# Two PSUM banks in turn for the row scores through the whole odd step of a fused attention and expert kernel

**Profiler page.** One profiled execution on the slowest core, in us unless ns is written; L12 is line 12 of the kernel. 1 busy time (PEld: TensorE's weight loads), 2 busy tenths in 40 slices (PEclk: granted clock), 3 DMA queues, 4 the chain that ended last, 5 costly groups with the idle time before them and its releaser, 6 DMA issues. The chain is left out here.

```text
span 1443.9 us, 25392 instructions
## 1 busy us (share of the span) xinstructions
PE 1313.3 (91%) x6528; PEld 889.2 (62%) x6528; DVE 976.9 (68%) x2327; ACT 706.5 (49%) x1186; POOL 735.1 (51%) x774
## 2 busy tenths in 40 slices
PE   6886999779999999999899999989999999999855
PEld 4664777436666666666566666656666666666533
DVE  6786678556777676677567767766676677667433
ACT  3545555335555554555455555544544555555411
POOL 1344222236655665555466656664665555655624
PEclk9998999869999999999999999999999999999977
DMA  5776321123333332332233333232322333222235
GB/s 181 211 209 188 94 64 59 60 75 111 85 90 99 102 89 83 113 97 84 77 95 106 89 99 101 79 102 85 104 88 82 110 94 87 91 87 73 73 131 198
DMA packets 108428, 149.60 MB, mean 104 GB/s; under 512 B 18880, under 2 KB 56896, under 8 KB 107136
## 3 DMA queue, kind: packets, MB, share of 16 engines
q1 hardware_dynamic: 107136, 143.80, 33.4%
q0 software_dynamic: 1152, 4.19, 0.7%
HBM read 109.40 MB, written 38.14 MB: 102 GB/s over the span
## 5 line engine op out<-in xcount | busy, mean ns | idle before, releaser
L1303 POOL TENSOR_TENSOR h<-h,scalar_rep 128x512 f32<-128x512 f32 (+1 forms) x128 | 165.2, 1291 | 402.3 <-DVE h L1119 346.4
L1198 ACT ACTIVATE prob<-score_ps 128x512 f32<-128x512 f32 x256 | 152.7, 597 | 361.4 <-PE score_ps L1396 359.7
L1058 DVE CUSTOM_DVE_ANT_0 max_ps<-max_ps,causal_bf 128x128 f32<-128x128 f32 (+3 forms) x419 | 213.0, 508 | 126.7 <-PE max_ps L1381 124.0
L84 PE MATMUL expert_gu<-x_hi,expert_w 128*128 128x512 f32 x384 | 189.2, 493 | 7.2 <-issue 7.2
L1263 POOL TENSOR_TENSOR eh_lo<-h,eh_hi 128x512 fp32r<-128x512 f32 (+1 forms) x128 | 161.2, 1279 | 16.2 <-ACT eh_hi L1154 13.2
L85 PE MATMUL expert_gu<-x_lo,expert_w 128*128 128x512 f32 x384 | 153.8, 401 | 0.0
L86 PE MATMUL expert_gu<-x_hi,expert_w 128*128 128x512 f32 x384 | 153.4, 399 | 0.0
L1381 PE MATMUL max_ps<-k_stack,q_stack 96*128 96x128 bf16 (+3 forms) x419 | 133.6, 319 | 18.2 <-DVE row_max L1058 13.4
L1381 PEld LDWEIGHTS max_ps<-k_stack,q_stack 96*128 96x128 bf16 x419 | 40.8, 97 | 148.7 <-DVE row_max L1058 82.4
L1396 PE MATMUL score_ps<-q_stack,k_stack 99*128 99x512 bf16 (+3 forms) x512 | 123.9, 303 | 5.7 <-ACT prob L1201 2.7
L84 PE MATMUL expert_out<-eh_hi,expert_w 128*128 128x512 f32 x256 | 110.4, 431 | 2.9 <-DVE eh_lo L1022 1.5
(11 more groups left out here) (191 smaller groups left out, 3160.5 us busy)
## 6 DMA issues: line engine op xcount, KB each, us to landing
soft_rep<-sw_scr SPq DMA_DIRECT2D x128, 128.0 KB
scalar_rep<-sw_scr SPq DMA_DIRECT2D x64, 256.0 KB, 3.6
qk_scr<-qk_split SPq DMA_DIRECT2D x64, 192.0 KB, 2.7
v_scr<-v_tok SPq DMA_DIRECT2D x8, 1024.0 KB, 3.9
v_stack<-v_scr SPq DMA_DIRECT2D x32, 256.0 KB, 3.2
y_scr<-low SPq DMA_DIRECT2D x32, 256.0 KB, 2.1
q_stack<-qk_scr SPq DMA_DIRECT2D x64, 96.0 KB
k_stack<-qk_scr SPq DMA_DIRECT2D x64, 96.0 KB
```

Of the source, the lines that this page charges most:

```text
L84: nc.tensor.matmul(out, w_hi, x_hi, start=start, stop=False)
L1058: nc.vector.tensor_tensor_reduce(out=bank[:, 0:wd], in0=bank[:, 0:wd], in1=g["causal_bf"][:, TT - wd:TT], scale=1.0, scalar=NEG, op0=ALU.a ...
L1198: nc.scalar.activation(o, s_ps[:], ACT.Exp, scale=SCALE).then_inc(exped, 1)
L1303: nc.gpsimd.tensor_tensor(h[c][rows], h[c][rows], srep[rows], ALU.mult).then_inc(scaled, 1)
```

**Old kernel.**

- median of 3 runs: 1448.73 us (1447.08 to 1458.76)
- profiled execution: 1445.6 us, span 1443.9 us
- mean granted TensorE clock: 0.967
- TensorE busy: 1313.3 us (91%)
- VectorE busy: 976.9 us (68%)
- GpSimd busy: 735.1 us (51%)
- ScalarE busy: 706.5 us (49%)
- row scores into max_ps: 419 matmuls, 133.6 us
- masked maxima of max_ps: 419, 213.0 us

**Computes.**

```python
xn = _layernorm(x)
# attention
scores = jnp.einsum('bhtd,bhsd->bhts', q, k) * scale
probs  = jax.nn.softmax(scores + causal, axis=-1)
y = jnp.einsum('bhts,bhsd->bhtd', probs, v)      # then y @ Wo + bo
# experts f = 0..7, w = softmax over the expert's 8 entries of the routing
xe   = xn + w @ muW.T
gate = silu(fused_linear(xe, gW, gqa, gqb, gs, w))
up   = fused_linear(xe, uW, uqa, uqb, us, w)
out += scalar_f * fused_linear(gate * up, dW, dqa, dqb, ds, w)
# fused_linear: x @ W.T + scale * sum_k w_k * (x @ qa_k.T @ qb_k.T)
x + attention(xn) + (experts(xn) + shared_expert(xn))
```

**Change tried.** In steps 1, 5 and 7 of each expert, slots L2, LR and O1 took max_ps each and waited for the maximum just before; now they take y_ps, max_ps and y_ps and wait for the maximum before that one. In step 3 the same holds for L2, LR and O1, and its other slots are as they were. The even steps are unchanged. The same function gives TensorE the bank and the count, and VectorE the bank.

```diff
         def bank_of(t, at):
 
-            if t == 3:
-
-                return (y_ps if at == "x2a" else ma_ps), (2 if at in ("x2a", "x2b") else 1)
             if t % 2 == 1:
-                return (y_ps if at in ("x1a", "x2a") else ma_ps), (2 if at in ("x1a", "x1b", "x2a", "x2b") else 1)
+                late = t == 3 and at in ("x1a", "x1b")
+                return (y_ps if at in ("x1a", "x2a", "L2", "O1") and not late else ma_ps), (1 if at == "x0b" or late else 2)
             return (s_ps if at == "x2a" else ma_ps), (2 if at in ("x2a", "x2b") else 1)
```

**After the run.** Change in run time: -0.95%.

The kernel after takes 1435.47 us (median of 6 runs, 1432.61 to 1436.92) against 1448.32 us for the kernel before in the same comparison: ratio 0.9905, 95% interval 0.9879 to 0.9932, so about 1% faster. The profiled execution took 1434.47 us, its span is 1432.8 us (before: 1443.9 us), and the mean granted clock 0.970 (before: 0.967).

The account below looks back on a forecast made before the run. TensorE was taken to set the pace. 31 odd steps x 0.26 = 8 us gained, less some 1 us at x0b and at loop boundaries, led to 1441.5 us, range 1434 to 1448.

Parts of the forecast that it names:

- O1: Last score slot of odd steps: load waits 0.53 to 0.54 us; with y_ps about 0.26 us a step goes, 8 us.
- The loop's end: Loop boundaries: part of a loss of some 1 us, counted together with the first score slot of even steps.
- What the first slot of an even step (x0b) gives back: Maximum ready near 740.4, TensorE there near 740.35, so nearly all is kept; loss some 1 us, loop boundaries included.
- L2 and LR: Odd-step slots after the low-rank products: loads wait only 0.27 and 0.28 us, so a second bank buys nothing.
- a few us: Steps in which VectorE has more work may add this much gain, outside the 8 us sum.
- The fear that denser matmuls would lower the clock: One 36 us slice at 0.6, not 0.97, adds about 14 us: 1463 us; slower by over 1% got 0.03.

**Why the prediction was right, and which of its steps were wrong.**

The time forecast was 1441.5 us with a range of 1434 to 1448, and 1435.47 us was measured. The direction and the first place, the last score slot of an odd step, were right; three steps were wrong. Two of them nearly cancelled, which is luck, and the third, a gain at the loop's end, brought the time to within 1.5 us of the range's lower end.

**The outcome's main causes.** Between the first and the last row score of the expert steps TensorE's stream is 15.1 us shorter (the medians fell by 12.9 us). 8.2 us is a wait for VectorE in the last score slot (O1) of 31 odd steps. 6.8 us is the loop: at its two jumps back, the idle of the weight loads fell from 4.00 and 3.78 us to 2.44 and 1.68 us, with fewer slow matmuls behind it. 3.7 us is another wait for VectorE, in slot L2 of step 5 of seven experts. 4.7 us was given back behind the first score slot (x0b) of the even steps. 1.6 us lies in the first step and is not the change's (below). The terms overlap by half a microsecond, since the slow matmuls behind a jump back lie behind that first slot too.

**O1: right.** The prediction took 0.26 us a step from the difference between a load that waits 0.53 us for a maximum and the ordinary 0.27 us. The way from the slot ahead to O1 fell from 1.83 to 1.56 us, 8.2 us in sum. With O1 alone changed the kernel took 1438.62 us, 0.9922 of before (0.9895 to 0.9949), and with O1 alone put back 1445.47 us, 0.9994 of before (0.9964 to 1.0025): this slot is most of the gain, the loop's part included. (In that comparison the kernel before took 1450.41 us.)

**The loop's end: wrong, and the largest miss.** The prediction counted the boundaries of the loop as a small loss, a part of 1 us. They gave 6.8 us in this pair of traces, and 4.7 us when the kernel after is set against the same kernel with O1 put back in step 7 alone. Here a wait cost more than its own length where it was the last one ahead of a jump back. While O1 of step 7 is held, TensorE's sequencer seems not to reach the jump (inferred from the packets' times): the 16 KB instruction packet of the next pass starts 1.0 to 1.3 us after O1 (six cases in three kernels with the wait); without the wait it starts 0.8 to 1.4 us ahead of O1 (eight cases in four kernels without). TensorE restarts 2.6 to 3.5 us after that start in all of them. With O1 changed in step 7 alone, the kernel took 1440.06 us, 0.9929 of before (0.9906 to 0.9952), though the slot waits only 7 x 0.27 = 1.9 us there, and its trace is 7.1 us shorter between the first and the last score; the full change with O1 put back in step 7 alone took 1442.08 us, 0.9938 of before (0.9908 to 0.9969), and its idles were 3.61 and 3.89 us. The 4.00 us of idle marked issue stood in the trace before, just behind an O1 that waited 0.54 us, with a 16 KB instruction packet in it; the question what the engine waits for there could have been asked of it. The Trainium skill, page "Runtime: NRT & Kernel Launch", section "Instruction fetch mechanics", says that instructions are refilled in 16 KiB blocks and that a taken branch to a target outside the two-page window forces a fetch ahead of further execution. The trace agrees: 16 KB packets on q8, and 1.4 to 4.2 us of idle at each jump back, whichever kernel.

**The clock behind the loop's end.** A long idle cost again behind itself. Before, the granted clock fell to the lower level, 1.2 GHz (0.50), behind the idle of 4 us; after, behind the idle of 2.44 us, it was low for less time, 0.71 and 0.72 of full speed in two stretches of 3 us. These are the windows behind the first jump back, before and after (window, us, busy time and instructions of PE, PEld, DVE, ACT and POOL, granted clock, DMA share, GB/s):

```profile
703.00:706.00 3.00, 1.31 (x3) 1.13 (x4) 0.00 (x0) 0.60 (x2) 1.84 (x2) 0.65 0.48 137
706.00:709.00 3.00, 3.00 (x9) 1.71 (x8) 0.36 (x2) 1.70 (x4) 2.50 (x2) 0.50 0.02 4
709.00:712.00 3.00, 3.00 (x19) 1.47 (x22) 1.80 (x8) 0.00 (x0) 0.00 (x0) 0.72 0.00 0
```

```profile
701.00:704.00 3.00, 3.00 (x13) 1.93 (x12) 0.36 (x2) 2.30 (x4) 2.20 (x3) 0.71 0.40 131
704.00:707.00 3.00, 3.00 (x22) 1.46 (x25) 1.80 (x8) 0.00 (x0) 2.09 (x2) 0.72 0.13 37
```

Around the second jump back the clock was 0.76 in 14 us before (idle 3.78 us) and full after (idle 1.68 us):

```profile
970.00:984.00 14.00, 10.41 (x58) 5.90 (x57) 4.46 (x16) 3.56 (x6) 7.47 (x9) 0.76 0.21 62
```

```profile
963.00:975.00 12.00, 10.02 (x67) 5.72 (x66) 6.02 (x21) 3.56 (x6) 7.67 (x9) 1.00 0.25 71
```

**What the first slot of an even step (x0b) gives back: the mechanism half right, the size wrong.** The prediction asked the right question, whether VectorE has O1's maximum ready when TensorE comes 0.25 us earlier to the next slot, and found that it just has. By the rows that is so: the score's load there still waits 0.27 to 0.28 us. But it put the loss at 1 us in all, loop ends included, and 4.7 us was lost. Just in time wasn't free there: the transposition behind the score starts its load 0.25 us after the score's and no longer 0.03 us, and the way to the next score (x1a) takes 1.08 in place of 0.89 us. With the score in that slot set to wait for an older maximum the way was 0.88 us again and the trace 5.2 us shorter between the first and the last score than after, at 1430.87 us, 0.9894 of before (0.9834 to 0.9954); by the times alone it isn't told from the kernel after.

**L2 and LR: right for most steps, wrong for step 5.** The prediction read an L2 that waited 0.27 us in step 1 and said that a second bank buys nothing in this slot. In step 5 of each expert but the last it waited 0.86 us, since VectorE has a piece of the next expert's weights to split there, 2.29 us in one instruction, and its maxima run late behind that. Before, in step 5 of expert 2, counted from 0 (the split, the two maxima behind it, the load in L2):

```profile
657.22 2.29 DVE L1041 TENSOR_TENSOR expert_w<-piece_raw,expert_w 64x256 fp32r<-64x256 f32 x1
...
659.54 0.43 DVE L1058 CUSTOM_DVE_ANT_0 y_ps<-y_ps,causal_bf 128x256 f32<-128x256 f32 x1
...
660.00 0.56 DVE L1058 CUSTOM_DVE_ANT_0 max_ps<-max_ps,causal_bf 128x384 f32<-128x384 f32 x1
...
660.67 0.10 PEld L1381 LDWEIGHTS max_ps<-k_stack,q_stack 96*128 96x128 bf16 x1 [0.86 <-DVE row_max L1058]
```

After, the same load waits for the maximum ahead of that one:

```profile
658.66 0.10 PEld L1379 LDWEIGHTS y_ps<-k_stack,q_stack 96*128 96x128 bf16 x1 [0.38 <-DVE row_max L1056]
```

That is worth 3.7 us in 7 steps (in step 5 of the last expert, without a split, the way to L2 was 1.80 us before and 1.79 us after); the prediction had only "a few us" for steps in which VectorE has more to do, outside its sum. Without O1's second bank 1.0 us of it comes back in O1, and the two slots alone were not told from nothing by the times.

**The sum.** 8.2 + 3.7 - 4.7 is 7.2 us, the forecast's figure, by two misses that cancelled. The loop's end made the rest, to the 13 us of the medians (1448.32 less 1435.47). The fear that denser matmuls would lower the clock didn't come true: the mean granted clock went from 0.967 to 0.970.

**What stays open.** The first step of the expert stage took 15.75 us before and 14.24 us after, but 15.89 us in another kernel with all of the change in it; this 1.6 us is taken for chance, and so are the 2 us at each end of the span. That the 16 KB packet is TensorE's isn't in the rows. Why the transposition starts 0.2 us late behind a just released score isn't settled: it follows the score's own wait, yet in O1 of the kernel before, where scores were released as late, the load behind came only 0.08 us after the score's, and for the experts outside the loop the transposition's was 0.12 to 0.15 us in place of 0.25 us. The low clock behind a jump back took a different share in each trace, so the loop's part isn't one number (6.8 us from before to after, 4.7 us from the kernel with O1 put back in step 7 to after, 8.0 us from before to the kernel with O1 alone), and its split into idle and slow matmuls isn't settled either.

**What to carry to other kernels.**

Measure a slot in each kind of step before saying that a wait there is short: here the one step with an extra instruction on the other engine held all that a second bank bought in its slot. A wait just ahead of a loop's jump back cost its length here and, on top, a longer idle before the next pass and slow matmuls behind that, so look at such a wait first. When a change brings an engine earlier to a wait, being just in time can cost too; see what stands behind the wait, and let it look one result further back where the buffer allows it.

**What was unexpected in the hardware.**

- A jump back of the loop left TensorE's weight loads idle for 3.6 to 4.2 us where a wait was pending just ahead of it, and for 1.4 to 2.4 us where none was (six and eight cases). The 16 KB instruction packet on q8 started 1.0 to 1.3 us after the load of the last score ahead of the jump in the first group and 0.8 to 1.4 us ahead of it in the second; TensorE restarted 2.6 to 3.5 us after the packet's start in both.
- The load of a transposition with waits of its own came 0.25 us after that of a score released only about 0.07 us ahead of its start, and 0.03 to 0.05 us after it where the score's wait had been over for longer. Behind scores released as late, a plain matmul's load came 0.08 us after (median of 31).
